# The last chunk of a layer's output in two halves of 256 columns, its rows by products with W1

### What is the reference?

```python
def _L1_gnn_ref(input, adj, weight, bias):
    support = input @ weight
    mask = (adj != 0).astype(support.dtype)
    rank = jnp.cumsum(mask, axis=1)
    deg = rank[:, -1:]
    k = jnp.minimum(deg, float(MAX_NEIGH))          # MAX_NEIGH = 100
    pos = rank - (deg - k)
    w = mask * jnp.where(pos > 0, 0.5 ** (k - pos), 0.0)
    return w @ support + bias
...
x = _layernorm(x + _L0_gnn_ref(x, adj, ...), axis=-1)
x = _layernorm(x + _L1_gnn_ref(x, adj, weight, bias), axis=-1)
```

### Which lines change?

The last chunk's eight units become two sides of 256 columns with four units each; a unit is now 10 blocks by 256 columns, read from the same loaded bytes. Each side has its own bank and its own finish. A side's rows come from two products with W1, with the copied sum as the stationary operand, so the second copy and the turn fall away for this chunk. The bias is added to the chunk's rows of X in advance, and the store of the last chunk becomes two stores.

```diff
@@ -106,8 +106,14 @@
-ORDER += [unit for unit in ((jc, (k + UNITS // 2) % UNITS) for jc in range(RESIDENT, CHUNKS) for k in range(UNITS))
+ORDER += [unit for unit in ((jc, (k + UNITS // 2) % UNITS) for jc in range(RESIDENT, CHUNKS - 1) for k in range(UNITS))
           if unit not in LATE]
+LAST = CHUNKS - 1
+QUARTERS = 4
+ORDER += [(LAST, QUARTERS * side + part) for side in range(2) for part in (2, 3, 0, 1)]
+OUTPUTS = CHUNKS + 1
...
+def complete(o):
+    if o >= LAST:
+        return max(u for u, (c, g) in enumerate(ORDER) if c == LAST and g // QUARTERS == o - LAST)
+    return max(u for u, (c, _) in enumerate(ORDER) if c == o)
...
+def finish(o):
+    first = complete(o) + 2
+    if o:
+        first = max(first, finish(o - 1) + 4)
     return first + 1 - first % 2
...
+def steps_ahead(o):
+    return LAST_STEPS * o - max(0, o - LAST)
...
+        def last_bank(side):
+            return bank(LAST - RESIDENT - 1 + side)[:, side * HALF:(side + 1) * HALF]
...
-            return adj[:, load_of(u) % RING, :].bitcast(U8)[:, g % 4 * WIDE:(g % 4 + 1) * WIDE]
+            rows = adj[:, load_of(u) % RING, :].bitcast(U8)
+            if jc == LAST:
+                side, part = g // QUARTERS, g % 2
+                return rows[:, 2 * part * WIDE:2 * (part + 1) * WIDE].rearrange("p (b c) -> p b c", b=2 * UNIT)[
+                    :, :, side * HALF:(side + 1) * HALF]
+            return rows[:, g % 4 * WIDE:(g % 4 + 1) * WIDE]
...
-            parts = ((0, CHUNKS - 1), (CHUNKS - 1, CHUNKS))
-            for a, b in parts:
-                sp.wait_ge(last_step, LAST_STEPS * b)
-                rows = slice(a * PER_CHUNK, b * PER_CHUNK)
-                sp.dma_start(out[:, rows, :], X[:, rows, :]).then_inc(stored, 16)
+            parts = ((0, LAST * PER_CHUNK, LAST), (LAST * PER_CHUNK, BLOCKS - 2, LAST + 1), (BLOCKS - 2, BLOCKS, OUTPUTS))
+            for a, b, outputs in parts:
+                sp.wait_ge(last_step, steps_ahead(outputs))
+                sp.dma_start(out[:, a:b, :], X[:, a:b, :]).then_inc(stored, 16)
...
+            def last_rows(side):
+                pe.wait_ge(yT_copied, LAST + side + 1)
+                pe.wait_ge(last_step, steps_ahead(LAST + side - 1) + 1)
+                for r in range(HALF // P):
+                    at = side * HALF + r * P
+                    last = nc.tensor.matmul(bank(TURN_BANK)[:, r * D:(r + 1) * D], hT[:, at:at + P], w1[:, :],
+                                            start=True, stop=True)
+                last.then_inc(o_turned, 1)
...
+            def last_weights_times_x(g, place, first):
+                side, part = g // QUARTERS, g % QUARTERS
+                out_bank = last_bank(side)
+                for n in range(3 * 2 * UNIT):
+                    third, b = n // (2 * UNIT), n % (2 * UNIT)
+                    block = 2 * UNIT * part + b
+                    rows = low[:, block, :] if third == 2 else hi_mid[:, block, third * D:(third + 1) * D]
+                    upper = n % 2
+                    last = nc.tensor.matmul(out_bank[upper * D:(upper + 1) * D, :], rows,
+                                            slot((place + 3) % RING)[:, b * HALF:(b + 1) * HALF], start=first and n < 2,
+                                            stop=part == 1 and n >= 3 * 2 * UNIT - 2, skip_group_check=True)
+                last.then_inc(w_used, 1)
...
-                for jc in range(CHUNKS):
+                for jc in range(LAST):
                     if u == finish(jc):
                         y_times_weight(jc)
                     if u == finish(jc) + 2:
                         turn_z(jc)
+                for h in range(2):
+                    if u == finish(LAST + h):
+                        last_rows(h)
...
-                for jc in range(CHUNKS):
-                    if u == finish(jc):
+                for jc in range(OUTPUTS):
+                    if u == finish(jc) and jc >= LAST:
+                        act.wait_ge(w_used, complete(jc) + 1)
+                        act.wait_ge(o_turned, jc)
+                        h = jc - LAST
+                        nc.scalar.activation(hT[:, h * HALF:(h + 1) * HALF], last_bank(h), ACT.Copy)\
+                            .then_inc(yT_copied, 1)
+                    elif u == finish(jc):
...
-                    if u == finish(jc) + 2:
+                    if u == finish(jc) + 2 and jc < LAST:
...
                     if u == finish(jc) + 6:
-                        std(0, LAST_STEPS * jc + 6, last_step, last_std)
+                        std(0, steps_ahead(jc) + (5 if jc >= LAST else 6), last_step, last_std)
...
+            def last_half(side, part):
...
+                if part == 0:
+                    dve.wait_ge(o_turned, LAST + side + 1)
+                    dve.wait_ge(bias_added, 1)
+                    step(nc.vector.tensor_tensor(a, bank(TURN_BANK)[:, 0:2 * D].rearrange("p (r d) -> p r d", d=D), rows,
+                                                 ALU.add))
+                    step(nc.vector.tensor_reduce(total, a, AX, ALU.add))
+                    step(nc.vector.scalar_tensor_tensor(b_, wide(total), -1.0 / D, a, ALU.mult, ALU.add))
+                    step(nc.vector.tensor_tensor(a, b_, b_, ALU.mult))
+                    step(nc.vector.tensor_reduce(total, a, AX, ALU.add))
+                else:
+                    dve.wait_ge(last_std, LAST + side + 1)
+                    step(nc.vector.reciprocal(scale, scale))
+                    step(nc.vector.tensor_tensor(rows, b_, wide(scale), ALU.mult))
...
             norm_part(CHUNKS - 1, RANKED - 1, 2)
+            nc.vector.tensor_tensor(chunk_rows(LAST), chunk_rows(LAST), bias, ALU.add).then_inc(bias_added, 1)
             for u in range(late[4], LAST_UNIT + 1, 2):
                 if u < ALL_UNITS:
                     convert(u)
-                for jc in range(CHUNKS):
+                for jc in range(LAST):
                     if u == finish(jc) + 5:
                         last_norm(jc, 0)
                     if u == finish(jc) + 7:
                         last_norm(jc, 1)
+                for h in range(2):
+                    if u == finish(LAST + h) + 5:
+                        last_half(h, 0)
+                    if u == finish(LAST + h) + 7:
+                        last_half(h, 1)
```

More of the change, by code:

```diff
@@ L122, in load_of @@
     jc, g = ORDER[u]
+    if jc == LAST:
+        return 2 * (jc - RESIDENT) + (g % QUARTERS < 2)
     return None if jc < RESIDENT else 2 * (jc - RESIDENT) + (g < 4)
@@ L127, in last_of_load @@
     return max(u for u in range(ALL_UNITS) if load_of(u) == n)
[L130 to L140, removed]
+def complete(o):
[6 more added lines that the diff above has]
+        first = max(first, finish(o - 1) + 4)
     return first + 1 - first % 2
-LAST_UNIT = finish(CHUNKS - 1) + 7
+LAST_UNIT = finish(OUTPUTS - 1) + 7
 E_STEPS0 = 2
@@ L279, in adjacency_layers @@
         last_std = sem("last_std")
+        bias_added = sem("bias_added")
         stored = sem("stored")
@@ L320, in bytes_of @@
                 return rows[:, :, g % 4 * UNIT * P:(g % 4 + 1) * UNIT * P]
-            return adj[:, load_of(u) % RING, :].bitcast(U8)[:, g % 4 * WIDE:(g % 4 + 1) * WIDE]
+            rows = adj[:, load_of(u) % RING, :].bitcast(U8)
+            if jc == LAST:
+                side, part = g // QUARTERS, g % 2
+                return rows[:, 2 * part * WIDE:2 * (part + 1) * WIDE].rearrange("p (b c) -> p b c", b=2 * UNIT)[
+                    :, :, side * HALF:(side + 1) * HALF]
+            return rows[:, g % 4 * WIDE:(g % 4 + 1) * WIDE]
         def weights_to(u):
             to = slot((u + 3) % RING).bitcast(U16)
+            if ORDER[u][0] == LAST:
+                return to.rearrange("p (b c) -> p b c", b=2 * UNIT)
             return to.rearrange("p (q r) -> p q r", q=PER_CHUNK) if ORDER[u][0] < RANKED else to
@@ L637, in unit_c @@
                 jc, g = ORDER[u]
+                if jc == LAST:
+                    if g % QUARTERS == 2:
+                        pe.wait_ge(yT_copied, LAST - RESIDENT + g // QUARTERS)
+                    pe.wait_ge(w_by_act if u % 2 else w_by_dve, u // 2 + 1)
+                    last_weights_times_x(g, u % 4, g % QUARTERS == 2)
+                    return
                 if rows_ready(g) > chunks_ready:
@@ L1130, in last_norm, with wide, step @@
                     step(nc.vector.tensor_tensor(chunk_rows(jc), b_, wide(rstd[:, 0, :]), ALU.mult))
+            def last_half(side, part):
+                done = [0, 5][part]
+                rows = X[:, LAST * PER_CHUNK + 2 * side:LAST * PER_CHUNK + 2 * side + 2, :]
+                a, b_ = norm[0][:, 0:2, :], norm[1][:, 0:2, :]
+                total, scale = sums[:, 0, 0:2], rstd[:, 0, 0:2]
+                def wide(v):
+                    return v.unsqueeze(2).to_broadcast([P, 2, D])
+                def step(ins):
+                    nonlocal done
+                    ins.then_inc(last_step, 1)
+                    done += 1
```

(3 more changed lines are left out.)

### What does the profiler show before the change?

One profiled execution on the slowest core, in us unless ns is written; L12 is line 12 of the kernel. 1 busy time (PEld: TensorE's weight loads), 2 busy tenths in 40 slices (PEclk: granted clock), 3 DMA queues, 4 the chain that ended last, 5 costly groups with the idle time before them and its releaser, 6 DMA issues.

```text
span 676.1 us, 17581 instructions
## 1 busy us (share of the span) xinstructions
PE 656.2 (97%) x7432; PEld 387.0 (57%) x7432; DVE 462.7 (68%) x493; ACT 369.3 (55%) x516; POOL 25.0 (4%) x59
## 2 busy tenths in 40 slices
PE   8999999999999999799999999999999999999995
PEld 5665555555545555577765555666566666465552
DVE  5989999999999998423346462864624615768884
ACT  2465656666656575776667666231411412677772
POOL 2101000000101000000000000000000000000000
PEclk9999999999999999999999999999999999999998
DMA  8999999999999999799999999999999997835401
GB/s 363 423 421 412 420 416 418 409 400 427 393 428 385 428 403 424 274 338 380 382 377 354 362 357 379 401 409 372 412 417 403 409 407 306 311 116 197 158 1 78
DMA packets 32689, 239.51 MB, mean 354 GB/s; under 512 B 3328, under 2 KB 3712, under 8 KB 11904
## 3 DMA queue, kind: packets, MB, share of 16 engines
q1 hardware_dynamic: 29040, 225.59, 83.7%
q10 hardware_dynamic: 3600, 13.20, 4.8%
HBM read 224.35 MB, written 14.42 MB: 353 GB/s over the span
## 4 chain that ended last, share of the span: by engine, by line
PE 85%; DMA 5%; DVE 4%; ACT 3%; issue 1%; ACTq 0%; DVEq 0%
PE psum L514 23%; PE psum L653 23%; PE psum L628 18%; PE psum L546 8%; DMA w_spill<-stage 4%; PE psum L673 4%; PE psum L678 4%; PE psum L543 4%; DMA low<-small 1%; DVE halves L946 1%; PE psum L606 1%; DVE halves L934 1%; DVE halves L1048 1%; ACT stage L848 1%; ACT w_bytes L774 1%
## 5 line engine op out<-in xcount | busy, mean ns | idle before, releaser
L653 PE MATMUL psum<-adj,t 128*64 128x256 f32 x1600 | 207.3, 379 | 0.0
L774 ACT ACTIVATE w_bytes<-psum,odd 128x512 f32 (+1 forms) x200 | 129.5, 685 | 88.9 <-PE psum L546 87.2
L514 PE MATMUL psum<-adj,e_now 128*64 128x512 f32 x640 | 170.2, 593 | 0.1
L653 PEld LDWEIGHTS psum<-adj,t 128*64 128x64 f32 x1600 | 116.3, 137 | 58.1 <-issue 0.5
L946 DVE TENSOR_TENSOR_SCAN halves<-halves 128x1280 bf16<-128x1280 bf16 x48 | 137.0, 2854 | 1.7
L628 PE MATMUL psum<-halves,hi_mid 128*64 128x512 bf16 x800 | 100.2, 380 | 1.4 <-DVE halves L1048 1.2
L1056 DVE TENSOR_SCALAR halves<-adj 128x2560 bf16<-128x2560 f32 x32 | 47.6, 1494 | 77.4 <-DMA adj<-adj_cols 60.0
L543 PEld LDWEIGHTS psum<-minus_ident,halves 128*64 128x64 bf16 x960 | 58.0, 110 | 21.8 <-issue 17.6
L546 PEld LDWEIGHTS psum<-big_ident,halves 128*64 128x64 bf16 x960 | 56.3, 110 | 22.9 <-issue 22.2
L628 PEld LDWEIGHTS psum<-halves,hi_mid 128*64 128x64 bf16 x800 | 44.9, 110 | 37.6 <-issue 2.7
L543 PE MATMUL psum<-minus_ident,halves 128*64 128x128 bf16 x960 | 65.3, 219 | 0.3 <-DVE halves L946 0.3
(11 more groups left out here) (89 smaller groups left out, 583.4 us busy)
## 6 DMA issues: line engine op xcount, KB each, us to landing
adj<-adj_cols SPq DMA_DIRECT2D x80, 1280.0 KB, 8.2
adj<-adj_rows SPq DMA_DIRECT2D x64, 1280.0 KB, 9.8
t<-adj_rows SPq DMA_DIRECT2D x16, 1280.0 KB, 10.1
adj<-w_spill SPq DMA_DIRECT2D x8, 1280.0 KB, 6.1
w_spill<-hi_mid ACTq DMA_DIRECT2D x8, 640.0 KB, 8.5
w_spill<-stage ACTq DMA_DIRECT2D x8, 640.0 KB, 9.0
adj<-row_spill SPq DMA_DIRECT2D x2, 1280.0 KB, 7.2
w_bytes<-x_cols SPq DMA_DIRECT2D x1, 1280.0 KB, 6.0
```

The source lines that it names most:

```text
L514: last = nc.tensor.matmul(bank(c // 2)[low_row:low_row + D, :], e_now[:, r, :], a_slot(j % A_RING)[:, k * CHUNK:(k + 1) * CHUNK], start=fi ...
L653: last = nc.tensor.matmul(h_of(s)[upper * D:(upper + 1) * D, :], t[:, block, :], adj[:, tile % RING, at + c0:at + c1], start=block == 0, s ...
L774: nc.scalar.activation(to, bank(turn_bank(i, n, last_tile)), ACT.Relu, bias=odd[:, int(SINGLE[half]):int(SINGLE[half]) + 1])\
```

### How long did it take before?

| | before |
|---|---|
| median of 3 runs (lowest to highest) | 678.23 us (675.39 to 679.0) |
| the profiled execution, its own time | 678.01 us |
| its span | 676.1 us |
| mean granted TensorE clock | 0.997 |
| TensorE busy | 656.2 us (97%) |
| VectorE busy | 462.7 us (68%) |
| ScalarE busy | 369.3 us (55%) |
| chain that ended last, by engine | PE 85%, DMA 5%, DVE 4%, ACT 3%, issue 1% |

### What was predicted before the run?

TensorE was taken as the bound until the last unit, with only the last chunk's finishing open. Saving 2.5 us there less 1.15 (0.4 root, 0.3 products, 0.45 bias) gave about 1.4 us: 676.8 us, range 674.3 to 679.0.

### Faster or slower?

New time over old: 0.9973, so close to no change.

| | before | after |
|---|---|---|
| median of 16 runs each (lowest to highest) | 677.43 us (675.33 to 679.0) | 675.17 us (673.45 to 677.08) |
| span of the profiled execution | 676.1 us | 675.0 us |
| mean granted TensorE clock | 0.997 | 0.998 |
| TensorE busy | 656.2 us | 657.9 us |

The ratio of the times, after to before, is 0.9973, with a 95% interval of 0.9961 to 0.9985: 1.8 us less, between 1.0 and 2.6. The two medians lie 2.3 us apart, which is within this interval.

The account below looks back on a forecast made before the run.

Parts of the forecast that it names:

- the store: After the last write, 2.14 us before the change: storing only a half may land slightly sooner, no size given.
- The main mechanism of the prediction: Last chunk's finishing, open after TensorE's products end, shrinks from 6.14 to 3.6 us, 2.5 less, before three things give part back.
- Where the time can come from: TensorE bounds until the last unit; only the last chunk's finishing lies open, 6.14 us from products' end to last write.
- Smaller matmuls cost nothing: In the last chunk's units, a pair with 256 columns keeps to its 0.107 us and a unit to its 1.62 us.
- VectorE's steps at half the width: In the last chunk's finish, steps with 128 elements take about 0.30 us, plus 0.04 between two; five take 1.7 us.
- The late square root costs 0.4 us: First half's root waits behind the second's copy; VectorE's first second-half step starts 1.36 us behind the products, not 0.97.
- A half's two products with W1 take 0.45 us in the tail, and 0.3 us where the first half's stand between two units of the second: Two small products cost 0.45 us after the products end; the first half's two, between units 77 and 78, cost 0.3 us.
- the tail: From the products' end to the last write: copy 0.38, two small products 0.45, VectorE 1.7, root to scaling 0.9; 3.6 us with gaps.
- The bias in advance costs 0.45 us: Added ahead of a conversion TensorE already waits for at 591.29, with no later wait absorbing it: 0.45 us lost.
- The sum: Over the whole kernel: 2.5 us saved in the finish less 1.15 us given back, about 1.4 us gained.

### Why was the prediction right, and where two of its steps missed?

The kernel became faster by 0.27% (0.15 to 0.39%), 675.17 us against 677.43 measured beside it. The prediction was 676.8 us, from a median of 678.23 before: 1.4 us less. The traces, compared from a common point in the stage ahead, show 1.37 us less. The main mechanism of the prediction was right; that its size came out within 0.03 us is luck, as the last point shows. The main cause: the last chunk's finish, which nothing covers, was cut from 6.14 to 3.73 us between the end of the products and the last write (and the store from 2.14 to 2.00), while the products came to end 1.18 us later. Most of the net gain is the split: with rows straight from W1 and the bias in advance but no split, 0.59 us of the 1.37 were left; with the split but each half multiplied, copied and turned to rows as before, 1.09. So the split adds 0.78 us to the other two parts, and the rows straight from W1 add 0.28 to the split.

- **Where the time can come from: right.** The prediction held that only the last chunk's finish lies open and that TensorE is the bound before it. The granted clock is 1.00 in the stretches of the last units, with TensorE busy without a gap, in both kernels.
- **Smaller matmuls cost nothing: right but for 0.03 to 0.04 us in two units.** 60 matmuls with 256 columns take 3.27 us where 28 with 512 and four with 256 took 3.24; over the chunk's eight units that is 0.14 us. They go in pairs into the two halves of the array's columns. The pace of 0.057 us that the prediction gave a pair with 128 columns is from start to start: the 16 matmuls that take 0.62 us with the end of the last one begin at 102.15, and the next group begins at 102.60, 0.056 us a pair. The Trainium skill, in "TensorE: Matmul & The Clock Gate", section "Part 3: Packing small matmuls — row/col tiling", has such matmuls run at the same time; the trace agrees, as a matmul comes every 0.054 us while 256 columns at 2.4 GHz, one in a cycle, would take 0.107 (an estimate).
- **VectorE's steps at half the width: right.** The prediction put one with 128 elements at 0.30 us; they took 0.29, with 0.04 between two. The Trainium skill, in "VectorE: DVE Perf Modes", section "The TRN2 errata", gives an fp32 addition (N + 151) / 0.96 ns, by which an estimate is 0.424 us for 256 and 0.291 for 128; the trace agrees with 0.42 to 0.43 and 0.29. So halving the width saves a third of a step, not half.
- **The late square root costs 0.4 us: wrong.** The prediction had ScalarE take the first half's square root behind the copy of the second half, and VectorE scale the first half behind that, so that the second half's first step started 1.36 us behind the products instead of 0.97. It started at 1.22, and with the root moved ahead of the copy it still started at 1.22. The copy and the two products with W1 let it start no sooner. Both paths end at the same moment, which is why the chain of waits could name VectorE. The path over the root was shorter than predicted, as the root began 0.28 us behind the start of a copy that takes 0.38; the path over the products was longer (next point). Had the products taken the predicted 0.45 us instead of 0.66, the late root would have cost about 0.2 us, an estimate from this difference.
- **A half's two products with W1 take 0.45 us in the tail, and 0.3 us where the first half's stand between two units of the second: too small.** They took 0.66 in the tail. With those of the first half between them, the last four units took 7.41 us (3.40 + 0.59 + 3.42) where they took 6.62 before; 0.07 of this is the price of the narrower matmuls, so 0.72 is theirs, and 0.42 were missed. The predicted 0.45 is what the two transposes of before take (0.44), which have one record each, while an fp32 product has two. In the kernel that was not split the eight records of its four such products took 1.10 us against 0.66 for the four records of two: 0.11 us for each further record, and the weight loads start 0.11 us apart. The 64 columns behind a load would need about 0.05 us, an estimate from the products of the other chunks, where four such records with 256 columns, two at a time, take 0.43. So the loads of 128 x 128 set the pace. The Trainium skill, "TensorE: Matmul & The Clock Gate", section "LDWEIGHTS (loading the stationary operand)", puts a load at its columns / 1.2 ns, by which an estimate is 0.107 us for 128; the trace agrees for the distance from load to load, though one load lasts 0.19.
- **The bias in advance costs 0.45 us: right in kind, 0.33 in size.** TensorE's wait for the conversion behind the last normalisation of layer 0 grew from 0.31 to 0.64 us, and nothing later absorbed it. With the bias back in the tail that wait returned to 0.31 and the tail grew by 0.33. So next to the split this part of the change is worth nothing: to the last write both kernels take 83.54 us.
- **The sum: near by luck.** The prediction had too much for the tail (3.6 + 0.4 = 4.0 us, measured 3.73), for the bias (by 0.12) and for the store, to which it gave no number (0.14 shorter): 0.53 us together. In the tail the 0.4 us of the late root fell away, but the products with W1 took 0.21 more. It had too little for the first half's products between the units (by 0.42) and for the narrower matmuls (by 0.14): 0.56 us together. These cancel.

The measured ratio would allow up to 1.2 us more gain than the traces show. The starts of the common point, 588.31 to 589.46 us in the six kernels, whose work ahead of it is the same, show that an execution drifts by over 1 us by itself. Whether a part of the measured 1.8 us is more than that was not tried.

### What carries over to other kernels?

When the last tile's finish is all that nothing covers, halve the tile: here that was worth 0.78 us net beside the other two parts, from 1.62 won in tail and store less 0.84 given back in the stage ahead. Work taken out of the tail must go where the bounding engine is not waiting for the one that does it: an addition moved ahead of a conversion that TensorE waited for cost 0.33 us, exactly what it saved. Before an order is blamed for a wait, check whether a second path ends at the same moment; if so, mending one alone brings nothing.

### What did the runs show of the hardware?

- An fp32 product with a stationary operand of 128 x 128 and 64 moving columns costs two weight loads, which start 0.11 us apart, and these, not the columns, set its pace: 0.66 us for two products, 1.10 for four. Multiplying by W1 and turning in one step is therefore not much cheaper than product, copy and turn at half width: 0.37 us up to the last write.
- A step of VectorE that the next one doesn't wait for is cheaper than its length: the conversion behind the addition of 0.43 us started 0.35 us after the addition's start.
- ScalarE overlapped two instructions in the same way: the square root started 0.28 us behind the start of a copy of 0.38.
- Conversions that read pieces of 256 bytes kept their pace, 1.50 us on VectorE and 2.33 on ScalarE, as for contiguous ones.
- A last store of half the size ended the run slightly sooner: 1.91 to 2.00 us from the last write to the end of the span in the four kernels that store 64 KB there, 2.14 and 2.16 in the two that store 128 KB.
